# Value products in groups of eight heads, six buffers of exponentials, two of the split q and k parts

## The edit

Value products are issued once for every four pairs (eight heads), the first four heads into columns 0 to 255 of the bank and the next four into columns 256 to 511, and one copy of 512 columns follows. The exponentials rotate through six buffers. The rings `full`, `high` and `low` have two buffers each. The first sixteen weight loads are issued in lots of 2, 4, 4 and 6 where they were in lots of 4, 4, 4 and 4, and the last lot also waits for the values.

```diff
--- before.py
+++ after.py
@@ -35,8 +35,9 @@
     LANES = 8
     MASK_LANE = 4
     AROWS = P - 2
-    RB = 4
+    RB = 2
     FAR = 8192
+    PROBS = 6
     CAP = NT
     RR = 4
     RW = T + 2 * K
@@ -136,7 +137,7 @@
                     st[n] = attention.enter_context(nc.sbuf_tensor(f"{name}{n}", [P, heads, T], F32R))
             vals = attention.enter_context(nc.sbuf_tensor("vals", [P, B * TC, P], F32))
             v_pad = attention.enter_context(nc.sbuf_tensor("v_pad", [P, 2, TC, H, 32], F32))
-            probs = attention.enter_context(nc.sbuf_tensor("probs", [P, 4, 2 * TC * T], F32))
+            probs = attention.enter_context(nc.sbuf_tensor("probs", [P, PROBS, 2 * TC * T], F32))
             o_sb = attention.enter_context(nc.sbuf_tensor("o_sb", [P, 2, 4, T], F32))
         with ExitStack() as late:
             y6 = late.enter_context(nc.sbuf_tensor("y6", [P, B, K, T], F32))
@@ -235,7 +236,7 @@
         LAG = 24
         BACK = LAG + 27
         NP = NA // 2
-        NG = NA // 4
+        NG = NA // 8
 
         def pair_at(a):
             return (a - LAG) // 2 if a >= LAG and (a - LAG) % 2 == 0 else -1
@@ -246,7 +247,7 @@
 
         def group_of(a):
             p = pair_at(a)
-            return (p - 3) // 2 if p >= 3 and p % 2 == 1 and (p - 3) // 2 < NG else None
+            return (p - 5) // 4 if p >= 5 and p % 4 == 1 and (p - 5) // 4 < NG else None
 
         RANKS_ON_POOL = 5
         events = {}
@@ -493,10 +494,12 @@
 
             for j in range(4, B):
                 sp.wait_ge(parts_out[j], PARTS_OUT[j % 2])
-            for n in range(4):
+            for n, ready in enumerate((range(0, 2), range(2, 6), range(6, 10), range(10, 16))):
                 if n:
                     sp.wait_ge(b_done, NP - 8 * (3 - n))
-                for e in range(4 * n, 4 * n + 4):
+                if n == 3:
+                    sp.wait_ge(v_ready, B)
+                for e in ready:
                     load_weights(Pair(e))
             sp.wait_ge(dispatched, 16 * K * B)
             for e in range(RR):
@@ -603,7 +606,7 @@
 
             def values(b):
                 if b >= 2:
-                    pool.wait_ge(pv_done, 4 * (b - 1))
+                    pool.wait_ge(pv_done, 2 * (b - 1))
                 for s in range(TC):
                     last = pool.tensor_scalar(v_pad[:, b % 2, s, :, 0:D],
                                               vals[:, b * TC + s, :].rearrange("p (h d) -> p h d", d=D),
@@ -775,17 +778,18 @@
                                        ACT.Copy).then_inc(xt_done, 1)
                 gq = group_of(a - 1)
                 if gq is not None:
-                    b, g = divmod(gq, 4)
+                    b, g = divmod(gq, 2)
                     act.wait_ge(pv_done, gq + 1)
                     if b >= 2 and g == 0:
                         act.wait_ge(x1_done, b - 1)
-                    act.activation(o_sb[:, b % 2, g, :], bank[6][:, 0:T], ACT.Copy).then_inc(os_done, 1)
+                    act.activation(o_sb[:, b % 2, 2 * g:2 * g + 2, :], bank[6].rearrange("p (g t) -> p g t", g=2),
+                                   ACT.Copy).then_inc(os_done, 1)
                 p = pair_of(a)
                 if p is not None:
                     act.wait_ge(b_done, p + 1)
-                    if p >= 4:
-                        act.wait_ge(pv_done, (p - 4) // 2 + 1)
-                    act.activation(probs[:, p % 4, 0:1024], score[p % 2][:, :], ACT.Exp, scale=1.0 / ROOT).then_inc(exp_done, 1)
+                    if p >= PROBS:
+                        act.wait_ge(pv_done, (p - PROBS) // 4 + 1)
+                    act.activation(probs[:, p % PROBS, 0:1024], score[p % 2][:, :], ACT.Exp, scale=1.0 / ROOT).then_inc(exp_done, 1)
             shared_tanh(1)
             act.wait_ge(soft, 1)
             act.activation(e6[:, :, :], e6[:, :, :], ACT.Exp).then_inc(softd, 1)
@@ -1236,19 +1240,20 @@
                     last.then_inc(b_done, 1)
                 gq = group_of(a)
                 if gq is not None:
-                    b, g = divmod(gq, 4)
-                    pe.wait_ge(exp_done, 2 * gq + 2)
+                    b, g = divmod(gq, 2)
+                    pe.wait_ge(exp_done, 4 * gq + 4)
                     if gq >= 1:
                         pe.wait_ge(os_done, gq)
                     else:
                         pe.wait_ge(taken, 4)
                     if g == 0:
                         pe.wait_ge(v_ready, b + 1)
-                    for c in range(TC):
-                        for i in range(4):
-                            pr = probs[:, (2 * gq + i // 2) % 4, :].rearrange("p (c i t) -> p i c t", i=2, c=TC)
-                            last = mm(bank[6][32 * i:32 * i + 32, 0:T], v_pad[:, b % 2, c, 4 * g + i, :],
-                                      pr[:, i % 2, c, :], start=(c == 0), stop=(c == TC - 1))
+                    for q in range(2):
+                        for c in range(TC):
+                            for i in range(4):
+                                pr = probs[:, (4 * gq + 2 * q + i // 2) % PROBS, :].rearrange("p (c i t) -> p i c t", i=2, c=TC)
+                                last = mm(bank[6][32 * i:32 * i + 32, q * T:q * T + T], v_pad[:, b % 2, c, 8 * g + 4 * q + i, :],
+                                          pr[:, i % 2, c, :], start=(c == 0), stop=(c == TC - 1))
                     last.then_inc(pv_done, 1)
                 for kind, b, c in events.get(a, []):
                     pe.wait_ge(*ring_freed(*ring_uses[u - 3]))
@@ -1259,7 +1264,7 @@
                         for i in range(TC):
                             last = tr(tb[0:H, i * P:(i + 1) * P], mx[:, b % 2, i, :], ident[:, :])
                     elif kind == "out":
-                        pe.wait_ge(os_done, 4 * (b + 1))
+                        pe.wait_ge(os_done, 2 * (b + 1))
                         for g in range(4):
                             last = tr(tb[:, g * P:(g + 1) * P], o_sb[:, b % 2, g, c * P:(c + 1) * P], ident[:, :])
                     elif kind == "back":
```

## The computation

```python
q = jnp.einsum('oc,bct->bot', Wq, target) + bq[None, :, None]
k = jnp.einsum('oc,bcs->bos', Wk, source) + bk[None, :, None]
v = jnp.einsum('oc,bcs->bos', Wv, source) + bv[None, :, None]
dot = jnp.einsum('bhdt,bhds->bhts', q, k) / math.sqrt(HEAD_DIM)
dot = mask * dot - (1.0 - mask) * NEG
amap = jax.nn.softmax(dot, axis=-1) * mask
out = jnp.einsum('bhts,bhds->bhdt', amap, v)
# x = x + tanh(g_xattn) * attention(layernorm(x), ctx)
# x = x + tanh(g_ffn) * moe(layernorm(x))
```

## Baseline

| | before |
|---|---|
| median of three runs | 378.82 us |
| the profiled execution: its time, its span | 379.08 us, 377.2 us |
| PE busy (TensorE matmul) | 323.7 us, 86% of the span |
| DVE busy (VectorE) | 235.5 us, 62% |
| ACT busy (ScalarE) | 163.8 us, 43% |
| POOL busy (GpSimd) | 189.4 us, 50% |
| value products, L1250, 32 groups | 35.6 us |
| attention in steady state | about 60 to 185 us |
| experts in steady state | about 240 to 320 us |

### One profiled run, no edit

One profiled execution on the slowest core, in us unless ns is written; L12 is line 12 of the kernel. 1 busy time (PEld: TensorE's weight loads), 2 busy tenths in 40 slices (PEclk: granted clock), 3 DMA queues, 4 the chain that ended last, 5 costly groups with the idle time before them and its releaser, 6 DMA issues.

```text
span 377.2 us, 6768 instructions
## 1 busy us (share of the span) xinstructions
PE 323.7 (86%) x2211; PEld 232.3 (62%) x2211; DVE 235.5 (62%) x670; ACT 163.8 (43%) x283; POOL 189.4 (50%) x241
## 2 busy tenths in 40 slices
PE   3048799498799999989797979999999999999964
PEld 1036466355465656545443368888888888888853
DVE  5757978376678787763478475554544554553476
ACT  5001176164555656666510134454544444443062
POOL 7875113015167878687467325545454545455100
PEclk9999999889999999998998999999999999999989
DMA  4899997637441628987862439999999544511595
GB/s 138 271 283 279 275 328 253 189 134 226 156 161 35 194 56 263 409 349 264 316 245 109 126 109 301 310 324 316 327 316 303 165 142 103 145 44 49 187 417 188
DMA packets 41714, 83.03 MB, mean 220 GB/s; under 512 B 6519, under 2 KB 31104, under 8 KB 40648
## 3 DMA queue, kind: packets, MB, share of 16 engines
q1 hardware_dynamic: 24720, 55.99, 45.9%
q10 hardware_dynamic: 11392, 13.46, 11.3%
q0 software_dynamic: 5568, 13.16, 9.1%
HBM read 54.03 MB, written 30.65 MB: 225 GB/s over the span
## 4 chain that ended last, share of the span: by engine, by line
PE 59%; DMA 13%; DVE 12%; SPq 5%; POOL 4%; issue 4%; ACT 1%; ACTq 1%; DVEq 1%; POOLq 0%
PE score L1336 8%; PE b L1216 6%; PE score L1340 5%; DVE mx L976 5%; PE b L1250 5%; PE score L1354 4%; PE b L1354 4%; PE score L1234 4%; PE score L1184 4%; PE b L1324 4%; DMA q_st<-q_parts 4%; PE score L1355 4%; PE b L1355 4%; DMA y<-routed 3%; SPq L427 2%
## 5 line engine op out<-in xcount | busy, mean ns | idle before, releaser
L976 DVE TENSOR_REDUCE mx<-b 128x2 f32<-128x512 f32 x128 | 82.7, 684 | 29.4 <-PE b L1216 29.2
L656 POOL DMA_INDIRECT routed<-y_sb,s_idx x66 | 64.2, 972 | 66.0 <-DVE s_idx L1068 40.3
L788 ACT ACTIVATE probs<-score 128x1024 f32<-128x1024 f32 x64 | 65.2, 1023 | 50.9 <-PE score L1234 50.9
L1216 PE MATMUL b<-k_st,q_st 126*128 126x256 f32 x256 | 60.2, 337 | 21.9 <-DMA q_st<-q_parts 16.6
L1216 PEld LDWEIGHTS b<-k_st,q_st 126*128 126x128 f32 x256 | 41.7, 200 | 45.8 <-DMA q_st<-q_parts 17.2
L619 POOL DMA_INDIRECT slots<-xn,slot_u x48 | 48.6, 1012 | 20.6 <-issue 18.4
L1089 DVE SCALAR_TENSOR_TENSOR hs<-th,score 128x256 f32<-128x256 f32 x33 | 13.9, 421 | 48.8 <-ACT th L805 46.3
L1234 PE MATMUL score<-q_st,k_st 128*128 128x512 f32 x128 | 42.7, 419 | 1.2 <-DMA q_st<-nm 1.2
L1250 PE MATMUL b<-probs,v_pad 128*32 128x256 f32 x512 | 35.6, 398 | 0.9 <-ACT o_sb L782 0.9
L1336 PE MATMUL score<-xe,w_sb 128*128 128x128 f32 x264 | 34.9, 275 | 0.3 <-ACT xe L798 0.3
L1336 PEld LDWEIGHTS score<-xe,w_sb 128*128 128x128 f32 x264 | 32.2, 192 | 0.6 <-issue 0.5
(11 more groups left out here) (176 smaller groups left out, 529.1 us busy)
## 6 DMA issues: line engine op xcount, KB each, us to landing
w_sb<-in_w_pair SPq DMA_DIRECT2D x32, 736.0 KB, 6.6
slots<-prod ACTq DMA_DIRECT2D x16, 536.0 KB, 5.3
rows<-slots SPq DMA_DIRECT2D x32, 268.0 KB, 4.6
y<-routed SPq DMA_DIRECT2D x8, 768.0 KB, 8.8
k_st<-k_parts SPq DMA_DIRECT2D x32, 128.0 KB
q_st<-q_parts SPq DMA_DIRECT2D x24, 128.0 KB
k_parts<-high SPq DMA_DIRECT2D x8, 256.0 KB, 3.4
routed<-y_sb,s_idx POOLq DMA_INDIRECT x66
```

What stands on the lines that cost most here:

```text
L656: pool.indirect_dma_start(out=routed, out_offset=bass.IndirectOffsetOnAxis(ap=s_idx[:, at:at + 1], axis=0), in_=y_sb[:, y_ring(e, i), :], ...
L788: act.activation(probs[:, p % 4, 0:1024], score[p % 2][:, :], ACT.Exp, scale=1.0 / ROOT).then_inc(exp_done, 1)
L976: dve.tensor_reduce(mx[:, b % 2, :, h % 2 * HP + h // 2], bank[a_bank[a]].rearrange("p (c s) -> p c s", c=TC), AX.X, ALU.max).then_inc(max ...
L1216: last = mm(bank[a_bank[a]][:, c * T:(c + 1) * T], q_st[b % 3][0:AROWS, h % 2 * HP + h // 2, c * P:(c + 1) * P], k_st[b % 3][0:AROWS, h // ...
```

## Measured

New time over old: 1.0216, so slower.

The changed kernel took 386.47 us (median of four runs, 385.71 to 389.09); the old one, on the same chips, 379.01 us (376.96 to 379.44). The ratio is 1.0216, 95% interval [1.0162, 1.0271]: slower by 2.2%, outside the range of 373.5 to 380.5. Medians and ratios here are taken over undisturbed executions alone, and a ratio can differ a little from that of the two medians.

The account below looks back on a forecast made before the run. The prediction took TensorE to bound the kernel where the change acts. From 378.8 us it took 3.8 us for sixteen saved array changes and gave back 2.0 us, for 377.0 us, range 373.5 to 380.5.

Parts of the forecast that it names:

- TensorE bounds the kernel where the change acts: Around the value groups: TensorE busy for 28.3 of 30 us, VectorE 24.7 and ScalarE 17.8, so TensorE sets the time.
- all sixteen saved changes of the array lie on the path: Value groups fall from 32 to 16; the sixteen vanished array changes were to save 3.8 us, all on the path.
- The saving of 0.24 us for each change between full array and strips: In each value group of 1.09 us, 0.85 us was taken as streaming and 0.24 us as changing to strips and back.
- 1.9 was said: On TensorE, a merged group of value products was to become a burst of about 1.9 us.
- The sum of 3.8 us: On TensorE, sixteen vanished changes from full array to strips and back were to save 3.8 us.
- The 0.21 us for each recorded product: In a value group, four recorded products follow one another in each 32-column strip, at about 0.21 us each.
- 0.85 was said: Streaming time of four heads' value products, also the extra behind the last exponential when the last group holds eight heads.
- The give-back of 1.0 us because VectorE cannot keep up between bursts: Between bursts TensorE asks for heads faster than VectorE, 82% busy, reduces them: 1.0 us given back.
- 1.0 us more behind the last exponential: At the attention's end, a last group of eight heads, 0.85 us more, and a wider copy: 1.0 us together.
- The rings of two: Two-deep rings should cost nothing: part 4's last piece leaves at 46.77, its buffer is wanted at 57.90.
- The way to slower that was named: Last weight lot, six pairs, delays the last tokens' dispatch and VectorE eats the saving: about 382 us; slower by over 1% 0.13.

## Review

### Why the prediction was wrong

The prediction was 377.0 us; the kernel took 386.47 us against 379.01 us before.

**The main cause.** Blocks of value products were taken out of places where they cost nothing and put where they cost time. With the blocks alone put back, four heads at a time in their old steps, and every other part of the change kept, the kernel took 379.3 us (ratio 1.0017 [0.9971, 1.0064]). With blocks still of four heads but in other steps it took 385.8 us. Two places had been free. One is a stretch of each batch, from its fourth head to its eleventh, in which VectorE sets the pace: it takes 6.66 us with a block in it (TensorE busy 6.09 us) and 6.66 us without (5.06 us). A steady batch, whose block from there now lies outside, takes 18.05 us where it took 17.28; with short blocks in other steps, one of them still in the stretch, it takes 17.28. The other place is TensorE's wait for the cleared slots in the fifth batch. The four heads that were done in it are now done ahead of the transfer that ends it; that transfer leaves 3.25 us later, and the wait ends at 107.14 us instead of 104.11. More than the block itself (0.87 us), the clock costs here: it fell to half in this batch of the changed kernel, for 3.1 us of time. That the moved blocks brought it down is not shown.

**That TensorE bounds the kernel where the change acts.** This was the step that failed. It rested on an average over 30 us, 28.3 us busy, and an average hides that TensorE and VectorE take turns. Within a batch TensorE's busy time matters only outside VectorE's stretch. So the sentence that all sixteen saved changes of the array lie on the path was wrong too, and worse, what was moved out of the stretch came onto the path.

**The saving of 0.24 us for each change between full array and strips.** The size was nearly right. Two old blocks with their scores took 1.56 us each; now one block of eight with its scores takes 2.43 us and the other scores 0.47 us: 2.90 against 3.12 us, a saving of 0.22 us, and the block lasts 1.87 us where 1.9 was said. The sum of 3.8 us would have been 3.5. The 0.21 us for each recorded product that the estimate used is not worked out from the score products beside it, whose 0.47 us for 1,024 columns fit it only roughly; that eight products more add 0.87 us, where 0.85 was said, bears it out.

**The give-back of 1.0 us because VectorE cannot keep up between bursts.** The right engine, but a term far too small. A steady batch became 0.77 us longer although the sum has it save 2 x 0.22 us, so 1.2 us were taken back in each of them, not 1.0 us in the whole kernel. Looking at which operations VectorE does between which two blocks, not at its 82% of busy time, would have shown it: the old timeline has VectorE without a gap from 134.35 to 141.7 us.

**Nothing was said of the fifth batch.** Its heads took 23.43 us where they took 19.82. By the same instructions at full clock later in the trace, 3.1 of these 3.6 us are half-speed clock. With the first placement's wait for the cleared slots taken away, the old kernel took 375.7 us and the changed one 383.0 us; by their ratios the distance is 1.7% where it was 2.2%, a difference within the noise. In the batch ahead, 0.9 us more were lost to a load of the stacks that took 5.52 us to land where it took 4.56; this is not shown to come from the change.

**1.0 us more behind the last exponential.** Wrong: from the last exponential to the end it is 193.7 us before and 193.6 us after. The last block of eight is longer, but the work behind it needs the tokens that GpSimd normalises (0.59 us of waiting before), and starts 3.10 us behind the last exponential in both.

**The rings of two and the larger last lot of weights.** Rightly put at nothing for the rings. The way to slower that was named, six weight pairs in the last lot holding up the dispatch, played no part: the kernel with the blocks in their old steps has that lot too and took 379.3 us.

**What stays open.** The shares differ between executions. In the profiled pair the steady batches, the fifth batch and the late load make up the 6.6 us. Over the nine kernels profiled, the time at which head 16 is reached, ahead of all value products, alone varied from 40.1 to 45.8 us. It was 43.3 us or more in four of the six that have the rings of two, and in none of the three with rings of four. In those four a load of the masks landed late (30.1 to 33.1 us) and the clock was at half for a while between 31 and 38 us; the ring's buffer had been free since about 12 us when VectorE, right behind the masks, wrote to it. Why they differ is not shown. Nor is what brings the clock down: it fell around waits of 2.42, 2.38 and 2.02 us and not around ones of 2.70 and 2.04 us in the same places, and the 2.38 us were in a kernel with the blocks in their old steps. A block of eight placed wholly inside VectorE's stretch, without the wait for the copy of the other block, was not tried.

### What to carry to other kernels

When two engines are both above 80% busy, cut the period into the stretches between their waits and ask for each which engine is busy throughout; work of the other engine is free there. Before fewer, larger blocks are made out of many small ones, look at what each small block stands in front of: one that fills a wait for a DMA or for another engine's chain is already free, and merging it with its neighbour can turn it into time, above all if it then stands ahead of what ends the wait. A saving of a quarter microsecond for each merge is lost as soon as one block of 1 us is uncovered for every four merges.

### What the runs showed of the hardware

- Merging two blocks in four strips of 32 columns, with products of the full array between them, saved 0.22 us, as seen in the starts of the neighbouring products. That this is the change of the array, there and back, is the likely reading; nothing isolates it.
- Eight fp32 value products of 256 columns, four side by side, add 0.87 us (a block of four heads takes 1.00 us, one of eight 1.87 us).
- Between 84 and 190 us the granted clock fell to half of full speed for 3.4 or 6.8 us at a time, and the same sequence of heads, scores and a block then took 6.23 us where it takes 4.57. With the same wait of 2.0 us ahead of it, one kernel lost the clock and another did not; and one lost it around a wait of 2.38 us where another kept it behind 2.70 us.
